# Rows of whole numbers for edge comparisons: from SBUF to a PSUM bank, with new orders of the steps

### What does this kernel compute?

```python
edge_index = stack([src, dst])                    # 2 x 33792
# layer 0
h = maximum(layernorm(x), 0)
q, k, v = h @ Wq + bq, h @ Wk + bk, h @ Wv + bv
adj = zeros((1024, 1024)).at[src, dst].set(1.0)
a = q @ k.T / sqrt(512)
a = a * adj + (1 - adj) * -1e6
x = x + softmax(a) @ v
# layer 1
h = maximum(layernorm(x), 0)
agg = segment_sum(h[src], dst, 1024)
deg = maximum(segment_sum(ones, dst, 1024), 1)
x = x + alpha * ((agg / deg[:, None]) @ W.T + b)
```

### What was edited?

The two rows of whole numbers now lie side by side in one SBUF tile; VectorE copies them once, as pairs seen as one f32, into PSUM bank 7, and both comparisons take them from there. The other input (the keys) and the output stay in SBUF. Bank 7 is no longer free for turned rows or for the bias product, so all four T steps, the bias product and the warm-up matmuls use bank 6, and T1, T2 and T3 each wait until VectorE has read the turned rows before. All four orders are new; each holds the same steps as before.

```diff
-PE_ORDER = ("Mk0 Mk1 c3 bb M0 c2 M1 c3 T0 T1 M2 c2 T2 M3 T3 c2 G0 G1 G2 G3 c2 V0 V1 c1 V2 c3 V3 V4 V5 c3 V6 c3 G4 c2 G5 "
-            "c2 G6 V7 c2 G7 c3")
-ACT_ORDER = ("sum0 sq0 sum1 sum2 k0 sum3 sq1 sq2 k1 rows0 rows1 sum4 k2 M0 T0 sq3 T1 rows2 M1 M2 rows3 T2 sum5 k3 M3 T3 "
-             "sq4 sum6 sq5 wv0 sum7 sq6 rows4 wv1 G0 sq7 G1 k4 G2 k5 rows5 rows6 T4 k6 G3 rows7 V0 T5 V1 T6 V2 k7 k8 V3 V4 "
-             "T7 k9 k10 V5 k11 k12 V6 G4 G5 G6 V7 k13 G7 k14 k15")
-DVE_ORDER = ("o8 bb o3 T0 T1 o1 M0 M1 M2 M3 T2 T3 gsum o1 usum turn4 o1 wv0 G0 wv1 G1 o1 G2 o1 turn5 o1 turn6 o1 dot0 G3 "
-             "dot1 V0 dot2 o1 V1 turn7 T4 T5 o1 dot3 o1 V2 T6 dot4 o3 V3 T7 o2 V4 dot5 o2 V5 dot6 V6 o1 G4 o3 dot7 o1 G5 "
-             "G6 V7 G7")
-POOL_ORDER = ("sum0 sq0 sum1 sum2 sq1 sum3 sum4 sq2 sq3 sq4 sum5 sum6 sum7 sq5 sq6 sq7")
+PE_ORDER = ("Mk0 Mk1 c1 bb c2 M0 c1 M1 c1 T0 c1 M2 c1 T1 M3 c1 T2 c2 T3 c1 G0 G1 G2 c3 G3 V0 c1 V1 c1 V2 c1 V3 c1 V4 c2 V5 "
+            "c1 V6 c3 G4 c2 G5 c1 G6 c1 V7 c2 G7 c3")
+ACT_ORDER = ("sum0 sum1 sum2 sq0 sum3 sq1 k0 sum4 M0 sq2 rows0 sum5 k1 T0 sq3 rows1 sum6 M1 T1 M2 rows2 k2 sq4 T2 k3 rows3 "
+             "M3 T3 wv0 sq5 wv1 rows4 sum7 sq6 rows5 k4 k5 G0 G1 G2 G3 rows6 V0 sq7 k6 V1 T4 T5 rows7 k7 T6 k8 V2 V3 T7 k9 "
+             "V4 k10 k11 V5 V6 G4 k12 G5 k13 G6 k14 V7 G7 k15")
+DVE_ORDER = ("o3 bb o3 M0 o2 T0 o2 T1 M1 M2 o1 T2 o1 M3 T3 gsum o1 usum o1 wv0 wv1 G0 G1 turn4 o2 turn5 G2 dot0 G3 dot1 dot2 "
+             "V0 o1 T4 turn6 o1 V1 o1 T5 o1 turn7 o2 dot3 V2 dot4 T6 V3 o3 T7 V4 o1 dot5 o1 V5 o2 dot6 V6 G4 o2 G5 o1 dot7 "
+             "o1 G6 V7 G7")
+POOL_ORDER = ("sum0 sum1 sq0 sum2 sum3 sq1 sum4 sq2 sum5 sq3 sq4 sum6 sq5 sum7 sq6 sq7")
 TURNED = 4
 ...
         iotaG0 = place("iotaG0", [P, NT, GRP], F32, r_R + 4 * KB)
-        iotaL = place("iotaL", [P, P], BF16, r_W1 + 15 * KB)
         genL = place("genL", [P, 2, P], BF16, r_W1)
 ...
         dsum = place("dsum", [P, N], F32R, r_e)
-        iotaW = small("iotaW", [P, NT * WIN], BF16)
+        iotas = small("iotas", [P, P + NT * WIN], BF16)
+        iotaL, iotaW = iotas[:, 0:P], iotas[:, P:P + NT * WIN]
         ident, ones_r = small("ident", [P, P], F32), small("ones_r", [P, P], F32R)
 ...
         bank = [ctx.enter_context(nc.psum_tensor(f"bank{i}", [P, 512], F32)) for i in range(8)]
+        ps_pairs = bank[7][:, 0:(P + NT * WIN) // 2]
+        ps_iotas = ps_pairs.bitcast(BF16)
+        ps_iotaL, ps_iotaW = ps_iotas[:, 0:P], ps_iotas[:, P:P + NT * WIN]
 ...
         consts = sem("consts")
-        tables = sem("tables")
+        tables, ps_tables = sem("tables"), sem("ps_tables")
         pool_chain, dve_chain = sem("pool_chain"), sem("dve_chain")
 ...
             act.wait_ge(consts, 2)
-            nc.scalar.activation(iotaL[:, :], iota_i[:, 0:P], ACT.Copy).then_inc(tables, 1)
-            nc.scalar.activation(iotaW[:, :], iota_i[:, 0:NT * WIN], ACT.Copy, bias=1.0).then_inc(tables, 1)
+            nc.scalar.activation(iotaL, iota_i[:, 0:P], ACT.Copy).then_inc(tables, 1)
+            nc.scalar.activation(iotaW, iota_i[:, 0:NT * WIN], ACT.Copy, bias=1.0).then_inc(tables, 1)
             act.wait_ge(src_low, 1)
 ...
                     nc.scalar.activation(hT[0][:, :, n * P:(n + 1) * P],
-                                         bank[6 + n % 2][:, :].rearrange("p (k c) -> p k c", k=KD),
+                                         bank[6][:, :].rearrange("p (k c) -> p k c", k=KD),
                                          ACT.Copy).then_inc(hT_hi, 1)
 ...
                                                     in1=top_f[:, :], op0=ALU.max, op1=ALU.min))
+                dve.wait_ge(tables, 2)
+                nc.vector.tensor_copy(ps_pairs, iotas[:, :].bitcast(F32)).then_inc(ps_tables, 1)
                 dve.wait_ge(ld_edges, 32)
 ...
                 dve.wait_ge(tables, 3)
+                dve.wait_ge(ps_tables, 1)
                 dve.wait_ge(past, 1)
 ...
                     nc.vector.tensor_tensor(ohL[:, q % RING, :, :].rearrange("p b (m two) -> p b m two", two=2),
-                                            bcast(iotaL[:, :].rearrange("p (m two) -> p m two", two=2), 1, BATCH),
+                                            bcast(ps_iotaL.rearrange("p (m two) -> p m two", two=2), 1, BATCH),
                                             bcast(lo_b[:, tiles, :], 2, P // 2), ALU.is_equal)
 ...
                         ohW[:, q % RING, :, 0:row].rearrange("p b (m two) -> p b m two", two=2),
-                        bcast(iotaW[:, 0:row].rearrange("p (m two) -> p m two", two=2), 1, BATCH),
+                        bcast(ps_iotaW[:, 0:row].rearrange("p (m two) -> p m two", two=2), 1, BATCH),
                         bcast(key_b[:, tiles, :], 2, row // 2), ALU.is_equal).then_inc(oh_ready, 1)
 ...
                     dve.wait_ge(bb_ps, 1)
-                    nc.vector.tensor_scalar(flag[:, :], bank[7][:, KD:KD + 1], 0.5, None, ALU.is_ge).then_inc(flag_ready, 1)
-                    nc.vector.tensor_scalar(windowed[:, :], bank[7][:, KD:KD + 1], 0.5, None, ALU.is_lt)
-                    nc.vector.tensor_reduce(bb[:, :], bank[7][:, 0:KD], AX.X, ALU.add).then_inc(bb_kept, 1)
+                    nc.vector.tensor_scalar(flag[:, :], bank[6][:, KD:KD + 1], 0.5, None, ALU.is_ge).then_inc(flag_ready, 1)
+                    nc.vector.tensor_scalar(windowed[:, :], bank[6][:, KD:KD + 1], 0.5, None, ALU.is_lt)
+                    nc.vector.tensor_reduce(bb[:, :], bank[6][:, 0:KD], AX.X, ALU.add).then_inc(bb_kept, 1)
                 elif step == "gsum":
 ...
                     nc.vector.tensor_tensor(hT[1][:, :, n * P:(n + 1) * P],
-                                            bank[6 + n % 2][:, :].rearrange("p (k c) -> p k c", k=KD), f(hi),
+                                            bank[6][:, :].rearrange("p (k c) -> p k c", k=KD), f(hi),
                                             ALU.subtract).then_inc(hT_lo, 1)
 ...
             for _ in range(WARM):
-                mm(bank[7][:, :].rearrange("p (r c) -> p r c", r=4), ones_r[:, :], bcast(ones_r[:, :], 1, 4), start=True, stop=True)
+                mm(bank[6][:, :].rearrange("p (r c) -> p r c", r=4), ones_r[:, :], bcast(ones_r[:, :], 1, 4), start=True, stop=True)
 ...
                     pe.wait_ge(strays, 2)
-                    mm(bank[7][:, 0:KD + 1], f(ones_r[:, :]), bprod[:, 0:KD + 1], start=True, stop=False, skip_group_check=True)
-                    mm(bank[7][:, KD:KD + 1], f(ones_r[:, :]), bprod[:, KD + 1:KD + 2], start=False, stop=True,
+                    mm(bank[6][:, 0:KD + 1], f(ones_r[:, :]), bprod[:, 0:KD + 1], start=True, stop=False, skip_group_check=True)
+                    mm(bank[6][:, KD:KD + 1], f(ones_r[:, :]), bprod[:, KD + 1:KD + 2], start=False, stop=True,
                        skip_group_check=True).then_inc(bb_ps, 1)
 ...
                         pe.wait_ge(consts, 4)
-                    if n == 1:
                         pe.wait_ge(bb_kept, 1)
-                    if n >= 2:
-                        pe.wait_ge(hT_lo, n - 1)
+                    if n >= 1:
+                        pe.wait_ge(hT_lo, n)
                     for k in range(KD):
-                        last = nc.tensor.transpose(bank[6 + n % 2][:, k * P:(k + 1) * P], h1[:, n, k * P:(k + 1) * P],
+                        last = nc.tensor.transpose(bank[6][:, k * P:(k + 1) * P], h1[:, n, k * P:(k + 1) * P],
                                                    ident[:, :])
```

More of the change, by code:

```diff
@@ L764, in _ @@
                         for u in range(2):
-                            nc.vector.tensor_scalar(genL[:, u, :], iotaL[:, :], gen_lo[:, bass.ds(2 * q + u, 1)], None,
+                            nc.vector.tensor_scalar(genL[:, u, :], iotaL, gen_lo[:, bass.ds(2 * q + u, 1)], None,
                                                     ALU.is_equal)
```

### What did one profiled run look like?

How to read it: one execution, slowest core, us unless ns; L and a number is a source line. 1 busy time by engine, 2 the same in 40 slices (tenths; PEclk the granted TensorE clock), 3 DMA queues, 4 the chain that set the end, 5 groups by cost and what they waited for, 6 DMA issues and landing times.

```text
span 226.2 us, 3206 instructions
## 1 busy us (share of the span) xinstructions
PE 221.9 (98%) x1210; PEld 179.3 (79%) x1210; DVE 175.1 (77%) x286; ACT 81.6 (36%) x143; POOL 78.3 (35%) x106
## 2 busy tenths in 40 slices
PE   8999999999999999999999999999999999999995
PEld 5466687888888888888888888888888888888884
DVE  5899999999999794779799999999565772172223
ACT  3478987351521531221444262433241402250000
POOL 4177248100000019981107483661761515000000
PEclk9999999999999999999999999999999999999999
DMA  6899400424300002063635325253304000002222
GB/s 200 291 395 397 162 3 0 135 57 131 98 0 3 0 3 95 8 178 100 178 124 158 93 96 143 72 158 93 96 0 185 0 0 3 3 0 80 105 96 93
DMA packets 15794, 22.80 MB, mean 101 GB/s; under 512 B 2081, under 2 KB 9249, under 8 KB 15649
## 3 DMA queue, kind: packets, MB, share of 16 engines
q1 hardware_dynamic: 14912, 22.16, 30.5%
q10 hardware_dynamic: 864, 0.40, 0.6%
HBM read 15.22 MB, written 7.34 MB: 100 GB/s over the span
## 4 chain that ended last, share of the span: by engine, by line
PE 87%; POOL 4%; ACT 3%; DMA 3%; SPq 1%; issue 1%; DVE 0%; DVEq 0%
PE bank L898 20%; PE bank L889 16%; PE bank L887 16%; PE bank L888 16%; PE bank L1055 13%; PE bank L914 6%; DMA xs<-in_x 3%; POOL rstd L407 1%; ACT h L482 1%; POOL nmr L414 1%; POOL nmean L404 1%; ACT h L499 1%; ACT h L502 1%; POOL var_e L412 1%; ACT M_hi L528 0%
## 5 line engine op out<-in xcount | busy, mean ns | idle before, releaser
L619 DVE TENSOR_TENSOR ohW<-iotaW,key_b 128x1280 bf16<-128x1280 bf16 (+4 forms) x33 | 25.2, 763 | 0.0
L887 PE MATMUL bank<-hT_hi,GT_hi 128*128 128x512 f32 x64 | 25.0, 391 | 0.0
L889 PE MATMUL bank<-hT_hi,GT_lo 128*128 128x512 f32 x64 | 24.9, 389 | 0.0
L887 PE MATMUL bank<-V_hi,pT_hi 128*128 128x512 f32 x64 | 24.9, 389 | 0.0
L889 PE MATMUL bank<-V_hi,pT_lo 128*128 128x512 f32 x64 | 24.9, 389 | 0.0
L888 PE MATMUL bank<-V_lo,pT_hi 128*128 128x512 f32 x64 | 24.9, 389 | 0.0
L1055 PE MATMUL bank<-A,h_hi 128*128 128x512 f32 x64 | 24.9, 389 | 0.0
L888 PE MATMUL bank<-hT_lo,GT_hi 128*128 128x512 f32 x64 | 24.9, 389 | 0.0
L1055 PE MATMUL bank<-A,h_lo 128*128 128x512 f32 x64 | 24.9, 389 | 0.0
L914 PEld LDWEIGHTS bank<-ohW,ohL 128*128 128x128 bf16 x334 | 18.5, 99 | 5.4 <-issue 3.9
L615 DVE TENSOR_TENSOR ohL<-iotaL,lo_b 128x1024 bf16<-128x1024 bf16 x33 | 22.6, 684 | 0.1
(11 more groups left out here) (135 smaller groups left out, 487.2 us busy)
## 6 DMA issues: line engine op xcount, KB each, us to landing
turned_dram<-turned SPq DMA_DIRECT2D x32, 128.0 KB, 2.3
pT_f<-turned_dram SPq DMA_DIRECT2D x8, 512.0 KB, 3.3
xs<-in_x SPq DMA_DIRECT2D x4, 512.0 KB, 8.7
out_dram<-o_sb SPq DMA_DIRECT2D x7, 256.0 KB, 2.0
wv_raw<-in_wv SPq DMA_DIRECT2D x1, 1024.0 KB, 11.8
wk_rows<-in_wk SPq DMA_DIRECT2D x1, 1024.0 KB, 13.2
wq_rows<-in_wq SPq DMA_DIRECT2D x1, 1024.0 KB, 11.6
rows_dram<-rows_tn SPq DMA_DIRECT2D x16, 64.0 KB, 2.3
```

What stands on the lines that cost most here:

```text
L619: nc.vector.tensor_tensor(ohW[:, q % RING, :, 0:row].rearrange("p b (m two) -> p b m two", two=2), bcast(iotaW[:, 0:row].rearrange("p (m t ...
L887: mm(out, lhs[0][a], rhs[0][b], start=(first and k == 0), stop=False)
L889: last = mm(out, lhs[1][a], rhs[0][b], start=False, stop=(final and k == len(pairs) - 1))
```

### What were the times without the change?

| | before |
|---|---|
| device time, median of 3 (lowest to highest) | 227.73 us (227.53 to 227.77) |
| span of the profiled execution | 226.2 us |
| TensorE (PE) busy | 221.9 us, 98% of the span |
| VectorE (DVE) busy | 175.1 us, 77% |
| ScalarE (ACT) busy | 81.6 us, 36% |
| GpSimd (POOL) busy | 78.3 us, 35% |
| idle time of PE that ended with a wait the profile names | 1.6 us in three waits (1.0, 0.4, 0.2) |
| idle time of DVE before the edge keys, ended by the load of dst_i | 1.8 us |
| chain that ended last, by engine | PE 87%, POOL 4%, ACT 3%, DMA 3% |

### What was predicted before the run?

TensorE and VectorE were taken as full, with only TensorE's idle time to win. The sum was 227.73 us less 0.55 to 1.0, plus 0 to 0.4: 227.1 us, range 226.0 to 228.8.

### Did it help?

Run time went up by 0.57%.

The changed kernel takes 228.87 us (median of 10 runs, 228.13 to 229.37) against 227.63 us for the kernel before in the same session (226.91 to 228.04). The ratio is 1.0057, with a 95% interval of 1.0042 to 1.0072: slower by over half a per cent, 1.2 us. Forecast were 227.1 us and a range of 226.0 to 228.8.

A forecast was written before the change was run, and what follows sets the result against it.

The forecast's parts named there:

- the sum had 0 to 0.4: Loss entered in the forecast sum against the gain, beside a VectorE copy and one shared bank for turned rows: 0 to 0.4 us.
- Comparisons stay at the same speed: VectorE's comparisons of 1024 bf16 values, rows in PSUM: expected to stay near 684 ns, two values a step.
- The rival, one value a step and 260 us: bf16 input in PSUM halves VectorE's comparison rate, adding some 37 us: about 260 us; slower of any kind had chance 0.24.
- GpSimd becomes faster: GpSimd's power operation and small product shorten beside VectorE's comparisons; first row tiles normed about a microsecond sooner.
- This reaches TensorE's idle time and wins 0.55 to 1.0 us: Sooner row tiles end TensorE idle time: 0.55 us seen, perhaps as much again hidden in modelled matmul ends.
- the idle time of 0.17 and 0.38 us: TensorE's idle time before a T step (0.17 us) and at 27.31 us, waiting for a kept group (0.38 us).
- The wait before the fourth turn costs up to half a microsecond: T3 follows T2 by two count steps, about 1 us, needing ScalarE's 0.6 and VectorE's 0.68 us between; may cost 0.5 us.
- the copy into the bank: One VectorE copy of the rows into PSUM, about 0.2 us, placed in VectorE's 1.8 us wait for the edges.

### Why was the prediction wrong?

**The main cause** is the new orders of the steps, not where the rows lie. The kernel before with only the four new orders, its rows in SBUF and two banks for the turned rows, took 228.9 us (ratio 1.0043, 1.0019 to 1.0067); the whole change took 228.87 us (ratio 1.0057); the whole change with the comparisons reading SBUF again took 228.89 us. TensorE, 98% busy, does the same work in all of them. The new orders ask for results just before VectorE and ScalarE have them: TensorE stood 1.07 us before the fourth turn (the fourth row tile through PSUM) in the changed kernel, where the kernel before showed 0.55 us of idle time in the same stretch. The orders up to the first G product are enough for the loss: with these alone new the kernel took 228.60 us (ratio 1.0045, 1.0030 to 1.0060) and stood 0.81 us before the fourth turn. The forecast was 0.6 us faster and the measured change 1.2 us slower: a gain of 0.55 to 1.0 us that did not come, and a loss of 1.2 us where the sum had 0 to 0.4.

**Comparisons stay at the same speed: right.** They were expected near 684 ns with the row in PSUM and measured 677; with the new orders and the row in SBUF it was 678, so the bank makes no difference. The rival, one value a step and 260 us, did not happen. The Trainium skill, "VectorE: DVE Perf Modes", in its perf-mode tier table gives `tensor_tensor` with any operand in PSUM as 1×, while the section on why PSUM operands drop a tier caps them at 2×_1P. The trace decides: 1024 bf16 values in 677 ns are no slower than from SBUF, and 512 f32 values take 677 ns too, so two values a step go on with one bf16 input in PSUM.

**GpSimd becomes faster: right.** Its values for the first tile were ready at 13.85 us for 14.92, the microsecond that was forecast. But ScalarE, by its new order, wrote that tile's rows only 0.37 us sooner (from 17.12 us for 17.49) and the second tile's later (20.20 for 18.92). GpSimd's power operation fell from 0.90 to 0.57 us and the small product from 0.81 to 0.19 us, its busy time from 78.3 to 69.8 us. By the Trainium skill, "SBUF — State Buffer", section "Who interferes with whom", a VectorE instruction with two SBUF inputs contends with a GpSimd instruction that reads SBUF, and one with at most one does not; both sides of that agree with these numbers.

**This reaches TensorE's idle time and wins 0.55 to 1.0 us: wrong, and the step that failed.** The prediction took the idle time of 0.17 and 0.38 us as won, as if the orders stayed. They did vanish, but the new orders put in 1.07 us. The shorter GpSimd operations ended no idle time: with them undone (the comparisons reading SBUF, all else as changed) the medians were 0.02 us apart. In the kernel before, ScalarE waited 0.62 and 0.20 us for GpSimd before the rows of the second and third tile; with the new orders it starts all of the first four tiles' rows without such a wait, wherever the rows of whole numbers lie. Its in-order queue wrote the fourth tile's rows only until 26.97 us, behind a turn and a copied count, and until 25.67 us in the kernel before.

**The wait before the fourth turn costs up to half a microsecond: mechanism named, size and lock missed.** The prediction saw that this turn follows the third by two count steps only, and its sum entered 0 to 0.4 us. TensorE waited 1.07 us. The single bank is one of two locks there: with two banks and the new orders the wait was still 0.81 us, for ScalarE's rows, and the time was 228.9 us all the same. Only with ScalarE's rows and VectorE's low parts moved forward did the bank count: 229.53 us with one, 228.93 us with two.

**The new orders themselves were priced at nothing.** The prediction said that TensorE's work is the same before and after, and its sum has no term for the order of the steps. (Its other small term, the copy into the bank, was 0.2 us and measured 0.31, inside VectorE's early wait, as expected.) With the fourth turn fed sooner the wait vanished and came back as 0.79 us at the fourteenth batch of one-hots, because TensorE's order now wanted that batch before a product of 2.8 us, and not after it. With that product put first too, that wait went, 0.44 and 0.20 us of other waits came behind it, and the time was 229.16 us. VectorE is full nearly throughout (37.56 of the 38 us from 28 to 66 in the changed kernel), so what is asked of it sooner is not there sooner.

**Why new orders at all.** The rows need a PSUM bank of their own, so the turned rows must share one, and the old orders do not bear that: with the rows in PSUM, one bank and the old orders the kernel took 235.71 us, and TensorE waited 5.4 us for the bank. The new orders bring that down to 228.87 us, still 1.2 us over the kernel before, and what the bank was given up for, the faster GpSimd operations, ends no idle time of TensorE in that kernel.

**What stays open.** What the orders after the first G product cost is not known. With these alone new the kernel took 228.69 us (ratio 1.0051, 1.0031 to 1.0071), but GpSimd kept its old order in that run, and ScalarE waited 1.83 us for it and TensorE then 0.71 us for ScalarE; the changed kernel has neither wait. The split into 0.52 us of idle time and the rest comes from one profile of each kernel, and the early part varies from run to run: with the same early orders the first G product started at 28.43 us in the kernel before and at 27.09 us in the kernel whose later half was new. That more and shorter blocks of counting cost time by themselves is read from traces, at 0.05 to 0.08 us a block (56.32 us with 21 batches in 9 blocks, 56.80 with 22 in 9, 57.13 with 22 in 13), and no run isolated it. Whether other orders, made for rows in PSUM and one bank, would beat the kernel before stays open; none of the four sets of orders run with the rows in PSUM did.

### What carries over to other kernels?

Before counting an engine's shorter operations as a gain, find which idle time of the full engine they end, and ask what else ends at the same moment: here two inputs of the same step came 0.16 us apart, and the list of waits named one. A hand-made interleaving of several full in-order queues is a matched set; a change that needs a new one (here by taking a bank) must be charged for it, and the quick test is to run the new orders alone on the old kernel. When a wait is removed and the time stays, look for the next wait downstream before blaming the first theory. And a run that mixes halves of two such sets can have a wait that neither set has: look for it before the halves are added up.

### What did the runs show of the hardware?

- TensorE's clock was full in the whole kernel before, but fell in the run with the old orders and one bank, after idle times of 3.30 and 2.10 us. The rows by stretch of that run (PE, PEld, DVE, ACT and POOL busy, then granted clock, DMA share, GB/s):

```profile
20.00:24.00 4.00, 0.70 (x6) 0.49 (x5) 3.65 (x6) 1.83 (x5) 1.61 (x5) 0.92 0.99 393
24.00:28.00 4.00, 4.00 (x20) 2.33 (x20) 0.69 (x1) 2.13 (x4) 0.00 (x0) 0.65 0.05 20
28.00:31.00 3.00, 2.98 (x20) 1.67 (x17) 2.71 (x5) 2.65 (x6) 0.00 (x0) 1.00 0.01 3
31.00:34.00 3.00, 0.92 (x12) 0.94 (x13) 1.79 (x3) 0.85 (x2) 0.00 (x0) 0.94 0.00 0
34.00:38.00 4.00, 4.00 (x24) 3.54 (x22) 3.52 (x10) 2.25 (x6) 2.65 (x5) 0.62 0.00 0
```

  A mean of 0.65 and 0.62 is a mix of the two levels, 1.2 and 2.4 GHz. TensorE had worked 0.70 of the 4 us and 0.92 of the 3 us before, and an M product took 2.95 us for 1.88. The idle time of 1.07 us in the changed kernel left the clock at 1.00. An idle time of TensorE can thus cost more than its length.

- One bf16 input of a comparison in PSUM costs nothing against SBUF (677 ns for 1024 values, against 684 in the kernel before and 678 with the new orders), and it frees GpSimd's small operations beside it (0.19 us for 0.81).
